# A graph layer and a top-2 expert layer: separate fp16 weight tensors, routing one step earlier, and another order within a step

**Profiler page.** How to read it: one execution, slowest core, us unless ns; L and a number is a source line. 1 busy time by engine, 2 the same in 40 slices (tenths; PEclk the granted TensorE clock), 3 DMA queues, 4 the chain that set the end, 5 groups by cost and what they waited for, 6 DMA issues and landing times.

```text
span 551.8 us, 13932 instructions
## 1 busy us (share of the span) xinstructions
PE 379.4 (69%) x4396; PEld 318.2 (58%) x4397; DVE 298.4 (54%) x928; ACT 268.8 (49%) x377; POOL 226.8 (41%) x260
## 2 busy tenths in 40 slices
PE   1899596697685410037778787787877878788852
PEld 1544375575574310036677676776767767677742
DVE  5437885875789714405544445544455445545532
ACT  4346755866875400016545365454554645455540
POOL 4000000227638776702445354453444444534434
PEclk9989967876885555559999899998999989999998
DMA  9912211202102162243444344343333323323201
GB/s 235 351 35 78 73 43 47 79 30 79 50 29 100 49 215 96 100 120 109 137 129 125 109 127 137 113 134 108 116 86 94 97 83 99 105 84 98 64 29 27
DMA packets 50069, 55.43 MB, mean 100 GB/s; under 512 B 6579, under 2 KB 42837, under 8 KB 50032
## 3 DMA queue, kind: packets, MB, share of 16 engines
q1 hardware_dynamic: 39760, 32.33, 21.0%
q0 software_dynamic: 8608, 21.51, 10.9%
q10 hardware_dynamic: 1664, 1.13, 0.7%
HBM read 31.42 MB, written 24.60 MB: 102 GB/s over the span
## 4 chain that ended last, share of the span: by engine, by line
PE 48%; issue 21%; POOL 15%; DVE 7%; ACT 6%; DMA 2%; SPq 1%; POOLq 0%; DVEq 0%; ACTq 0%
POOL rows L465 12%; PE zz L807 8%; PE zz L809 6%; PE zz L808 6%; PE msg L823 5%; PE msg L824 5%; PE msg L825 5%; PE zz L692 2%; PE msg L820 2%; POOL rt L498 2%; ACT XN L587 2%; PE bank L781 2%; DMA X<-in_x 1%; PE msg L781 1%; DVE UH L1065 1%
## 5 line engine op out<-in xcount | busy, mean ns | idle before, releaser
L626 ACT ACTIVATE zz<-zz,sc 128x1024 f32<-128x1024 f32 x69 | 75.1, 1088 | 193.1 <-PE zz L809 193.1
L807 PE MATMUL zz<-XN,weights 128*128 128x128 f16 x552 | 102.5, 223 | 51.4 <-issue 44.8
L1296 DVE SCALAR_TENSOR_TENSOR SR<-msg,SR 128x128 f32<-128x128 f32 x138 | 42.1, 346 | 129.7 <-PE msg L825 129.6
L506 POOL DMA_INDIRECT rows<-SR x70 | 68.9, 985 | 98.3 <-DVE SR L1296 87.5
L808 PE MATMUL zz<-XN,weights 128*128 128x128 f16 x552 | 102.0, 222 | 0.0
L809 PE MATMUL zz<-XN,weights 128*128 128x128 f16 x552 | 102.0, 222 | 0.0
L823 PE MATMUL msg<-weights,w1f 128*128 x552 | 101.9, 222 | 0.0
L824 PE MATMUL msg<-weights,w1f 128*128 x552 | 101.8, 222 | 0.0
L825 PE MATMUL msg<-weights,ADJ 128*128 x552 | 101.6, 222 | 0.0
L514 POOL DMA_INDIRECT out_rows<-SR x68 | 66.8, 982 | 77.5 <-DVE SR L1296 66.5
L1288 DVE SCALAR_TENSOR_TENSOR ADJ<-zz,sc,w1f 128x1024 f16<-128x1024 f32 x69 | 88.0, 1276 | 12.0 <-ACT w1f L632 12.0
(11 more groups left out here) (207 smaller groups left out, 598.0 us busy)
## 6 DMA issues: line engine op xcount, KB each, us to landing
SR<-rows SPq DMA_DIRECT2D x138, 132.0 KB, 2.1
X<-in_x SPq DMA_DIRECT2D x8, 512.0 KB, 4.2
ADJ<-in_adj SPq DMA_DIRECT2D x8, 512.0 KB, 3.9
w1f<-in_L_ffn_W SPq DMA_DIRECT2D x1, 2048.0 KB, 11.4
rows<-SR POOLq DMA_INDIRECT x70, 2.5
out_rows<-SR POOLq DMA_INDIRECT x68, 2.3
rows<-padrow SPq DMA_DIRECT2D x8, 132.0 KB, 3.2
rows<-SR,pos POOLq DMA_INDIRECT x64, 2.4
```

The costliest lines, as they stand in the source:

```text
L506: pool.indirect_dma_start(rows[:, :], bass.IndirectOffsetOnAxis(ap=R[:, q, POSB:POSB + 1].bitcast(I32), axis=0), R[:, q, :], None, bounds_ ...
L626: nc.scalar.activation(zz[u % 2][:], zz[u % 2][:], ACT.Gelu, scale=sc[:, 2:3]).then_inc(g_ready, 1)
L807: mm(z, wh, xt[:, u % DEEP, 2 * k], start=True, stop=False)
```

**Starting point.**

- time, median of 3 runs: 555.24 us (553.37 to 556.55)
- the profiled execution: time / span: 553.77 us / 551.8 us
- busy: PE / PEld / DVE / ACT / POOL: 69% / 58% / 54% / 49% / 41%
- stage A with the writes of the lists: from the start to about 243 us
- stage B: from about 243 us to the end
- mean granted TensorE clock, 140 to 160 us / 300 to 400 us (1.00 is full): 0.83 / 0.97

**Computes.**

```python
x = x + gnn(layernorm(x), adj, W_msg, W_upd, bias)
x = x + ffn(layernorm(x), Wr, br, ln_g, ln_b, W1, b1, W2, b2)

def gnn(x, adj, ...):                       # x (64, 128, 128), adj (64, 128, 128) int32
    h = einsum('bnf,fu->bnu', x, W_msg)
    msg_sum = einsum('bij,biu->bju', adj, h)
    deg = sum(adj, axis=1)
    messages = where(deg > 0, msg_sum / maximum(deg, 1), 0)
    return relu(einsum('bnf,fu->bnu', x, W_upd) + messages + bias)

def ffn(x, ...):                            # 8192 tokens, D = 128, E = 8 experts, H = 512
    logits = xt @ Wr + br                   # xt is the normalised row
    top_p, top_idx = top_k(softmax(logits), 2)
    weights = top_p / top_p.sum()
    xn = (xt - mean) * rsqrt(var + eps); xe = xn * ln_g[e] + ln_b[e]
    y = gelu(xe @ W1[e] + b1[e]) @ W2[e] + b2[e]
    return sum over the two chosen experts of weight * y
```

**Change tried.** The one tensor `weights` is replaced by 16 tensors of [128, 8, 128] fp16, one for each part and chunk. The factors that share their memory during stage A are held in two halves. The logits are no longer taken from the twice normalised rows `XT`: PE transposes the residual rows of SR as soon as they stand, multiplies them with a centred Wr (computed once, on PE), and DVE scales the product by the inverse root `r3`. POOL's two small products (`back`) are gone. First statistics run 4 groups ahead of the residual instead of 3, ACT takes the roots and the turned rows before its other work of the step, and logits, `route`, `pow`, `ranks` and `places` run one step sooner; `scatter` keeps its step. The fp16 weight parts are made one step later.

```diff
-        weights = sb("weights", [P, 4, C, E, P], F16)
-        w1h, w1l, w2h, w2l = ([weights[:, k, c] for c in range(C)] for k in range(4))
+        w1h, w1l, w2h, w2l = ([sb(f"{name}{c}", [P, E, P], F16) for c in range(C)]
+                              for name in ("w1h", "w1l", "w2h", "w2l"))
...
-        mmat = weights[:, 0].rearrange("p c e n -> p (c e n)").bitcast(F32)[:, 0:E * P]\
-            .rearrange("p (e n) -> p e n", e=E)
-        last_of = weights[0:E, 1].rearrange("p c e n -> p (c e n)").bitcast(F32)[:, 0:E * P]\
-            .rearrange("p (e n) -> p e n", e=E)
+        def as_factors(w):
+            return w[:].rearrange("p e n -> p (e n)").bitcast(F32).rearrange("p (e n) -> p e n", e=HE)
+
+        mmat = [as_factors(w1h[k]) for k in range(2)]
+        last_of = [as_factors(w1l[k])[0:E] for k in range(2)]
+        centre = as_factors(w2l[0])[:, 0]
         b2sc = XNT[0:2].rearrange("p h n -> p (h n)").rearrange("p (e n) -> p e n", e=E)
         b2hi32 = UH[0:2].rearrange("p g d -> p (g d)")[:, 0:E * D].rearrange("p (e n) -> p e n", e=E)
...
-            def back(n):
-
-                pool.wait_ge(r2_ready, 2 * (n + 1))
-                if n >= 1:
-                    pool.wait_ge(back_ready, 2 * n)
-                pool.tensor_tensor(vr2[:], ve[:, n % 2, 1], r3[:, n % 2, 1], ALU.mult).then_inc(back_ready, 1)
-                pool.wait_ge(back_ready, 2 * n + 1)
-                if n >= 4:
-                    pool.wait_ge(lg_used, 2 * ((n - 4) // PAIR + 1))
-                pool.tensor_tensor(back2[:, n % 4], vr2[:], r3[:, n % 2, 0], ALU.mult).then_inc(back_ready, 1)
-
             def step(j):
                 if group(j):
                     tokens_of(j)
-                if group(j - 1):
-                    back(j - 1)
                 if j == 2:
                     pool.wait_ge(amax_in, 1)
                     pool.partition_all_reduce(amax_all[:], amax[:], P, RMAX).then_inc(amax_out, 1)
                 if group(j - 4):
                     scatter(j - 4)
-                b = batch(j, 3)
+                b = batch(j, 2)
                 if b is not None:
                     pool.wait_ge(gap_ready, b + 1)
                     pool.tensor_tensor(rt[:, 7], euler[:], rt[:, 6], ALU.pow).then_inc(ex_ready, 1)
...
-                    act.wait_ge(x2_ready, 2 * m)
+                    act.wait_ge(x2_ready, 2 * m - 1 + k // 2)
...
+            def roots(j):
+                if group(j):
+                    act.wait_ge(ve2_ready, 2 * (j + 1))
+                if group(j + 3):
+                    act.wait_ge(ve1_ready, j + 4)
+
+                if group(j - 1):
+                    act.wait_ge(r2_ready, 2 * j)
+                if group(j + 2):
+                    act.wait_ge(r1_ready, 2 * (j + 3))
+                nc.scalar.activation(root[:, lines(j)], ve[:, j % 2, lines(j)], ACT.Sqrt).then_inc(root_ready, 1)
+
+            def turned_rows(n):
+                for h in range(2):
+                    act.wait_ge(xt_done, 2 * n + h + 1)
+                    if n >= 1:
+                        act.wait_ge(lg_done, 2 * n)
+                    nc.scalar.activation(XTT[:, h], bank[h], ACT.Copy).then_inc(xtt_ready, 1)
 
             def step(j):
                 m = j + 1
...
                     if group(j - 1):
                         normalize_again(j - 1, 2 * k)
                         normalize_again(j - 1, 2 * k + 1)
+                if group(j):
+                    roots(j)
+                    turned_rows(j)
...
-                                             scale=r3[:, (n + 1) % 2, 2, g:g + 1]).then_inc(xn_ready, 1)
-                if group(j - 1):
-                    for h in range(2):
-                        act.wait_ge(xt_done, 2 * (j - 1) + h + 1)
-                        nc.scalar.activation(XTT[:, h], bank[h], ACT.Copy).then_inc(xtt_ready, 1)
+                                             scale=r3[:, (n + 1) % 4, 2, g:g + 1]).then_inc(xn_ready, 1)
+                if j < 0 and has_roots(j):
+                    roots(j)
                 if -1 <= j <= 0:
                     for e in range((j + 1) * 4, (j + 2) * 4):
                         act.wait_ge(w1_product, e + 1)
                         nc.scalar.activation(w1f[:, e], bank[(RK, LG)[e % 2]], ACT.Copy).then_inc(w1_kept, 1)
-                if 4 <= j < 4 + C:
-                    c = j - 4
+                if 5 <= j < 5 + C:
+                    c = j - 5
...
-                if has_roots(j):
-                    if group(j):
-                        act.wait_ge(ve2_ready, 2 * (j + 1))
-                    if group(j + 3):
-                        act.wait_ge(ve1_ready, j + 4)
-
-                    if group(j - 1):
-                        act.wait_ge(r2_ready, 2 * j)
-                    if group(j + 2):
-                        act.wait_ge(r1_ready, 2 * (j + 3))
-                    nc.scalar.activation(root[:, lines(j)], ve[:, j % 2, lines(j)], ACT.Sqrt).then_inc(root_ready, 1)
...
+                pe.wait_ge(centre_ready, 1)
+                pe.wait_ge(gnn_w, 16 * N_GNN_W)
+                mm(bank[7][:, 2 * E:3 * E], centre, wr[:], start=True, stop=True).then_inc(setup_pe, 1)
...
+            def turn_normalized(m):
                 if m >= 1:
                     pe.wait_ge(uh_ready, 4 * m)
-                if m >= 3:
-                    pe.wait_ge(xtt_ready, 2 * (m - 2))
+                if m >= 2:
+                    pe.wait_ge(xtt_ready, 2 * (m - 1))
                 for h in range(2):
                     pe.wait_ge(xn_ready, G * m + HG * (h + 1))
                     for g in range(HG):
                         last = nc.tensor.transpose(bank[h][:, g * P:(g + 1) * P], XN[:, m % 2, h * HG + g, :], ident[:])
                     last.then_inc(xnt_done, 1)
...
+            def turn_rows(n):
+                for h in range(2):
+                    pe.wait_ge(x2_ready, 2 * n + h + 1)
+
+                    pe.wait_ge(uh_ready, 4 * (n + 1) + h + 2 if group(n + 1) else 4 * STEPS)
+                    for g in range(HG):
+                        last = nc.tensor.transpose(bank[h][:, g * P:(g + 1) * P],
+                                                   SR[:, n % SLOTS_SR, h * HG + g, RES:RES + D], ident[:])
+                    last.then_inc(xt_done, 1)
+
             def logits(n):
-                for h in range(2):
-                    pe.wait_ge(xt_ready, G * n + HG * (h + 1))
-                    if h == 0:
-                        pe.wait_ge(uh_ready, 4 * min(n + 3, STEPS))
-                        if n >= 1:
-                            pe.wait_ge(xtt_ready, 2 * n)
-                    for g in range(HG):
-                        last = nc.tensor.transpose(bank[h][:, g * P:(g + 1) * P], XT[:, h * HG + g, :], ident[:])
-                    last.then_inc(xt_done, 1)
                 if n == 0:
...
-                        last = mm(bank[LG][:, gg * E:(gg + 1) * E], XTT[:, h, g * P:(g + 1) * P], wr[:],
+                        last = mm(bank[LG][:, gg * E:(gg + 1) * E], XTT[:, h, g * P:(g + 1) * P], small_cols[:, 2 * E:],
...
             def step(j):
-                b = batch(j, 4)
+                if group(j + 1):
+                    turn_normalized(j + 1)
+                b = batch(j, 3)
                 if b is not None:
                     ranks(b)
                 if b == BATCHES - 1:
                     totals()
+                if group(j + 1):
+                    products(j + 1)
+                if group(j):
+                    turn_rows(j)
                 if group(j + 1):
                     messages(j + 1)
                 if j == -2:
                     small_columns()
                 if -1 <= j <= 0:
                     w1_products(range((j + 1) * 4, (j + 2) * 4))
-                if group(j - 1):
-                    logits(j - 1)
+                if group(j):
+                    logits(j)
...
             def route(b, stats):
                 v.wait_ge(lg_done, 2 * PAIR * (b + 1))
-                v.wait_ge(back_ready, 2 * PAIR * (b + 1))
-                to_once = back2[:, b % 2 * PAIR:(b % 2 + 1) * PAIR].rearrange("p r g -> p (r g)")
-                tt(l, bank[LG][:, 0:BG * E].rearrange("p (g e) -> p g e", g=BG), wide(to_once), ALU.mult)\
+                once = r3[:, b * PAIR % 4:b * PAIR % 4 + PAIR, 0, :].unsqueeze(3).to_broadcast([P, PAIR, G, E])
+                tt(l.rearrange("p (r g) e -> p r g e", r=PAIR),
+                   bank[LG][:, 0:BG * E].rearrange("p (r g e) -> p r g e", r=PAIR, g=G), once, ALU.mult)\
                     .then_inc(lg_used, 1)
...
                 stats1 = Nothing()
-                if has_roots(j - 1):
+                if has_roots(j) and j < 0:
+                    inverse_roots(j)
+                if has_roots(j - 1) and j > 0:
                     inverse_roots(j - 1)
                 if group(j):
                     residual(j)
                     stats2 = Statistics(lambda g: SR[:, j % SLOTS_SR, g, RES:RES + D], st2, mv2)
```

(135 more changed lines are left out.)

**Effect.** Faster: a run takes 13.0% less time than it did.

The changed kernel takes 482.1 us as the median of 4 runs (480.2 to 483.9), against 554.3 us before; the ratio is 0.870, with a 95% interval of 0.864 to 0.875. The forecast was 521 us, 500 to 540: the sign was right, the size was not.

A forecast was written before the change was run, and what follows sets the result against it. The prediction took POOL's list writes, waiting for `pos`, and PE's stream, with 51.4 us idle put down to issue, as the bounds. It summed 555 - 29 - 5 = 521 us, range 500 to 540.

The forecast's parts named there:

- 29 us less in the stage that handles the graphs and writes the expert lists: Stage that writes the expert lists: the last batch's writes end near 206 or 207 us, against 236.
- 5 us less in the expert network: PE's stream: separate tensors may shorten address work in the issue gap, counted as 5 of 51.4 us idle.
- the good case: PE's idle time ahead of the first up-product: 25 us of the 51.4 saved instead of 5.
- the expert places come in step 3 instead of step 4: First stage: the change makes the first `pos` in step 3, not step 4, which is 19.0 us sooner.
- the shorter step: DVE steps: inverse roots no longer wait for ACT's last work, 2 us off each step, 17 us instead of 19.0.
- The first places: First `pos` on DVE: at about 94 us instead of 118.7, from 19 us and 3 x 2 us saved.
- Later batches: Places after the first: the second two steps on at 128 us, the third at 162, the last at about 186.
- the last list write: POOL's list writes: the last batch takes 20 us from about 186 and ends near 206 or 207 us.
- The way to the other side: First stage: steps grow from 19 to 24 us, costing 40 us against 19 saved, 576 us; 0.05 for slower.

**Why the prediction had the sign right and the size wrong.**

The forecast was 29 us less in the stage that handles the graphs and writes the expert lists, and 5 us less in the expert network, 521 us in all. Measured were 482.1 us: 11.3 us less in the first and 62.1 us less in the second. Both terms had the right sign and the wrong size: the first was too large, the second far too small.

**The main cause: PE's address arithmetic.** Of the 73.5 us by which the profiled span fell, 62.1 lie in the expert network, and they come from the separate weight tensors alone. The kernel before with nothing but these tensors took 490.5 us, and the changed kernel with the single tensor put back took 544.2 us; the expert network took 246 us with sixteen tensors and 308 us with one, whatever the order of the first stage. PE reads the weights through registers, and its sequencer issued 17 register instructions in each pair of tiles, 133 ns apart; nine of them stood between the two halves of the up-product, behind a table read of 0.33 us in the median, and the queued products ran out meanwhile. With sixteen tensors there are 8, four of them at that place. With four tensors (12 and 6) the time was 499.8 us, between the two. In all of these kernels the up-products are recorded with the same 223 ns, so it is not the products that became faster.

**The step that failed there** was to count 5 us, and 25 in the good case, of the 51.4 us of idle time ahead of the first up-product, because the row names it only "issue". The idle time fell by 42.8 us on that row alone, by 6.8 us ahead of the transposes of the next tile and by 2.0 us ahead of the bias product, 51.6 us on these three rows. And the idle column understates a gap: behind one, a product cost 0.23 us of the chain instead of 0.06, so PE's busy time fell by 11.9 us as well. Over the whole stretch, PE's idle time fell by 50.1 us (75.2 before, 25.1 after), and 50.1 + 11.9 are the 62.0 us by which it became shorter. What would have settled it ahead of time was in the trace of the kernel before: the register instructions stand there with their times and lines, and they fill the gap end to end.

The Trainium skill's page "Perfetto Trace Analysis", section "Sequencer-only Instruction (DRAIN, etc)", says that the profiler reports only the execution of such an instruction and neither what goes before nor the tail behind. The trace agrees: a register instruction is recorded with 74 ns, and the next one starts 133 ns after it.

**The first stage: the routing a step sooner.** That the expert places come in step 3 instead of step 4 held, and so did the shorter step: 17 us were forecast, and from step 2 to step 7 a step (one pass of the first stage's loop, here from the statistics of one group's residual to the next group's) took 16.4 us (18.9 before, over the same steps). The step that failed was to start this count from step 0 and at the old time. The first places were forecast for 94 us and came at 116.7, since steps 0 and 1 took 27.1 and 28.5 us where the kernel before took 18.3 and 17.0; step 2 was 16.9 us behind the old kernel's, which eats nearly all of the saved step. Later batches were late as well (the second at 143.7 us, for 128, and the third at 179.5, for 162), and the last list write was issued by 225.4 us, for 206 or 207.

A good part of that loss is one ordering. The factors of the first-layer products were left behind the statistics of a fourth group on DVE, PE waited 7.7 us for them, and the four products took 16.0 us at the lower clock level (granted 0.50, 1.2 GHz) instead of 8.3 us at 0.99. With the factors made one step sooner step 2 came at 85.6 instead of 95.1 us and the kernel took 468.4 us, 13.7 us less by the medians and 9.1 us less between the two profiled executions. What this mended is step 0, which took 17.4 instead of 27.1 us: the products started at 25.3 instead of 33.0 us, though the clock fell to the lower level at 29.6 us here too.

What remains of the late start, about 7.5 us at step 2, lies in step 1, which took 30.0 us even so (17.0 in the old kernel). No run tried it. PE's message products of the third group (PE's timeline of the kernel before, of the changed one, and of the one with sooner factors), on which the residual of step 2 rests, are late already:

```profile
60.95 1.87 PE L701 MATMUL msg<-UH,AF 128*128 128x129 f32 x12
```

```profile
79.35 1.95 PE L707 MATMUL msg<-UH,AF 128*128 128x129 f32 x16
```

```profile
69.90 1.95 PE L707 MATMUL msg<-UH,AF 128*128 128x129 f32 x16
```

They start 18.4 us later than in the old kernel, and 9.0 us later with the sooner factors. In the new order PE turns rows and makes logits ahead of them, which took some 3.5 us in both traces, and the second four products of the first layer ended at 57.3 us with sooner factors, against 53.0 in the old kernel. That these two are the rest is argued from the traces, not shown by a run. A 4.4 us maximum of W1 on DVE stands on the chain as well, but it does so in the old kernel too, at 66.3 us, so it does not explain the delay.

**The way to the other side** was that logits, turned rows and roots hang on the residual of the same step and would stretch each step to 24 us. From step 2 on it did not happen: the steps got shorter, 16.4 us on average. In step 1 some of it may have: the logits and turned rows are among the work that then stood ahead of PE's messages.

**What to carry to other kernels.**

When a page puts idle time of PE down to issue, list the sequencer's own instructions in that gap before pricing a change: here nine address instructions of 133 ns each filled it, and their number, not their data, set the time. Where weights are picked by a register, lay them out so that one computed offset serves all parts, and put what address work is left where enough products are queued. When a loop is rolled one step forward, price its prologue apart from its steady state: one producer left at the end of a longer prologue step cost 13.7 us here by the medians.

**What the runs showed of the hardware.**

- A register instruction of PE's sequencer with six operations took 133 ns from one to the next and is recorded with 74 ns (42 ns with two operations, 60 with four); a read of four registers from SBUF took 333 ns in the median, and up to 582, in the expert network of the kernel before; behind a gap in the stream the next product cost 0.17 us more than its 0.06. The Trainium skill's page "TensorE: Matmul & The Clock Gate", section "Wait — 56ns, not 53.3ns?", gives about 55.6 ns from start to start for 128 columns at the upper clock level, and the trace agrees with 0.06 us.
- The granted clock fell from 1.00 to 0.50 at 29.6 us in the kernel with sooner factors, where PE had been busy for the whole 6.8 us before, and at 29.7 us in the changed kernel, where it had been idle since 25.3 us. So a stretch without idle time did not keep the upper level here, and what did in the kernel before, over the same products, stays open.
